# Early aggregation in both halves, larger loads, three groups normalised on GpSimd, and a reordered end

**Profile.** How to read it: one execution, slowest core, us unless ns; L and a number is a source line. 1 busy time by engine, 2 the same in 40 slices (tenths; PEclk the granted TensorE clock), 3 DMA queues, 4 the chain that set the end, 5 groups by cost and what they waited for, 6 DMA issues and landing times.

```text
span 386.7 us, 9985 instructions; the slowest of 8 cores (382.6 to 386.7 us)
## 1 busy us (share of the span) xinstructions
PE 331.8 (86%) x3956; PEld 215.1 (56%) x3956; DVE 318.8 (82%) x702; ACT 292.4 (76%) x581; POOL 239.1 (62%) x256
## 2 busy tenths in 40 slices
PE   2702246999999999999999999979999999999982
PEld 2601112444554554554554554537899999999971
DVE  0798999699889889889888888876889888988893
ACT  1034798499998998989899576433899999999992
POOL 1533276269786886877778665530367666676792
PEclk9865586799999999999999999999999999999998
DMA  7999995055656555555555655567499999999435
GB/s 190 310 327 335 323 322 162 4 115 100 93 89 87 95 87 86 93 88 88 93 88 88 92 88 89 103 177 241 148 285 289 314 298 306 304 304 305 153 133 211
DMA packets 40238, 68.67 MB, mean 178 GB/s; under 512 B 2656, under 2 KB 19552, under 8 KB 40192
## 3 DMA queue, kind: packets, MB, share of 16 engines
q1 hardware_dynamic: 40144, 67.92, 67.7%
q0 software_dynamic: 48, 0.13, 0.1%
HBM read 51.13 MB, written 16.90 MB: 176 GB/s over the span
## 4 chain that ended last, share of the span: by engine, by line
PE 50%; ACT 23%; DMA 14%; DVE 6%; issue 4%; SPq 1%; POOL 0%; DVEq 0%
PE ps L1076 14%; DMA x_image<-x_dram 14%; PE ps L1077 14%; PE ps L1078 14%; ACT sq L863 11%; ACT kv L889 10%; PE ps L1106 6%; ACT ostd L860 2%; DVE orstd L630 2%; DVE stats L414 1%; DVE obn L622 1%; SPq L353 1%; PE ps L1061 1%; DVE sq L617 0%; DVE u L502 0%
## 5 line engine op out<-in xcount | busy, mean ns | idle before, releaser
L1076 PE MATMUL ps<-wkv_hi,x_image 128*128 128x496 f16 x256 | 96.7, 378 | 7.0 <-POOL x_image L970 6.3
L1077 PE MATMUL ps<-wkv_lo,x_image 128*128 128x496 f16 x256 | 96.3, 376 | 0.0
L1078 PE MATMUL ps<-wkv_hi,x_image 128*128 128x496 f16 x256 | 96.3, 376 | 0.0
L522 DVE TENSOR_TENSOR kv<-ps,kvtab 128x992 f32<-128x992 f32 x63 | 74.9, 1190 | 24.1 <-PE ps L1078 23.5
L809 ACT ACTIVATE sq<-kv 128x992 f32<-128x992 f32 x63 | 65.1, 1033 | 26.3 <-DVE kv L522 25.1
L546 DVE TENSOR_REDUCE ssum<-sq 128x32 f32<-128x992 f32 x63 | 71.1, 1130 | 0.0
L1125 PE MATMUL ps<-sq,x_image 128*128 128x256 f16 x256 | 69.8, 273 | 0.2 <-DVE sq L601 0.2
L1127 PE MATMUL ps<-sq,x_image 128*128 128x256 f16 x256 | 69.8, 273 | 0.0
L1126 PE MATMUL ps<-sq,x_image 128*128 128x256 f16 x256 | 69.8, 273 | 0.0
L986 POOL TENSOR_TENSOR kv<-kv,factor 128x512 f32<-128x512 f32 x63 | 66.0, 1048 | 4.9
L992 POOL TENSOR_TENSOR x_image<-x_image,kv 128x1024 f32<-128x1024 f32 x23 | 54.2, 2357 | 23.0 <-ACT kv L889 11.3
(11 more groups left out here) (144 smaller groups left out, 467.8 us busy)
## 6 DMA issues: line engine op xcount, KB each, us to landing
x_image<-x_dram SPq DMA_DIRECT2D x57, 512.0 KB, 11.8
kvtab<-vrow_dram SPq DMA_DIRECT2D x64, 248.0 KB, 5.2
y_dram<-x_image SPq DMA_DIRECT2D x23, 512.0 KB, 4.8
kv<-x_dram SPq DMA_DIRECT2D x4, 512.0 KB, 7.9
y_dram<-kv SPq DMA_DIRECT2D x4, 512.0 KB, 5.8
kvtab<-x_dram SPq DMA_DIRECT2D x3, 512.0 KB, 5.9
y_dram<-kvtab SPq DMA_DIRECT2D x3, 512.0 KB, 4.0
y_dram<-x_image SPq DMA_DIRECT2D x4, 256.0 KB, 3.3
```

The lines of the kernel that those rows point to most:

```text
L522: dve.tensor_tensor(kept_places(kv[q][:]), heads(kv_ps[p % KVPS]), heads(kvtab[p % TABR][:, :, 0:KV]), ALU.add).then_inc(kv_evac, 1)
L1076: pe.matmul(out, hi(c, g)[:, px], wkv_hi[:, c, :], start=c == 0, stop=False)
L1077: pe.matmul(out, hi(c, g)[:, px], wkv_lo[:, c, :], start=False, stop=False)
L1078: return pe.matmul(out, lo(c, g)[:, px], wkv_hi[:, c, :], start=False, stop=c == CH - 1)
```

**Timings so far.**

| what | before |
|---|---|
| median of 3 runs | 387.19 us (387.1 to 388.03) |
| profiled execution, its own time | 388.46 us |
| span of its slowest core | 386.7 us (cores 382.6 to 386.7) |
| PE busy | 331.8 us (86%) |
| DVE busy | 318.8 us (82%) |
| ACT busy | 292.4 us (76%) |
| POOL busy | 239.1 us (62%) |
| DMA packets | 40238, 68.67 MB |

**Computes.**

```python
# x: (8, 256, 128, 128) f32; n = 128*128 pixels, 8 heads of 32 channels
u  = group_norm(x, G=32, eps=1e-5)                # over 8 channels x 128 x 128 pixels
xs = tokens(u)                                    # (b, n, 256)
q  = (xs + pos) @ Wq.T + bq                       # pos: sine embedding, rows and columns
k  = layer_norm((xs + pos) @ Wk.T + bk, per head) * gK + bK
v  = layer_norm(xs @ Wv.T + bv, per head) * gV + bV
scores = einsum('bhnd,bhne->bhde', k, v) / n      # 32x32 per head
out = layer_norm(2 * (q @ scores), over 256 channels) * g_ln + b_ln
return x + image(out)
```

**Patch.**

- Loads take four groups each (8 KB a row), with loads of two and one group at the end of each half; before, all took two.
- The first 28 groups' statistics are aggregated ahead in both halves (before, in half 1 alone), and the group variance is one instruction in place of two.
- Groups 3, 7 and 11 of half 0 are normalised by GpSimd in four instructions each, not by VectorE in one; 13 groups are early, not 14.
- The fillers ahead of half 1's group sums are 17, from 60 finished groups, not 14 from 56; four filler products follow, not one.
- At the last pairs the scores 58 and 59 move out of the last projection, the last squares go ahead of ScalarE's root of the pair before, VectorE sums that pair after it has evacuated the last, and the last factors lie in PSUM. The two closing products of zeros are gone.
- The first tile of the last stage begins with the high parts of the matrix, and the matrix's three parts lie in three other banks.
- At the end, groups 29 and 30 are finished and stored by halves, in turn with the last group's steps.

```diff
-LGROUPS = 2
-LOADS = CH * GROUPS // LGROUPS
+LGROUPS = 4
 LQ = 8
-EARLY = 14
+EARLY = 13
 LATE = 3
-DVE_EARLY_AT = {4: 3, 8: 7, 12: 11}
+POOL_EARLY = (3, 7, 11)
 FIRST_PART = 28
+def _loads():
+    sizes = [[4] * 7 + [2, 1, 1], [4] * 5 + [2] * 5 + [1, 1]]
+    return [(c, sum(sizes[c][:i]), size) for c in range(CH) for i, size in enumerate(sizes[c])]
+LOADS = _loads()
...
-        m_ps = ps[:, 0:3, :].rearrange("p m (j d) -> p m j d", j=CH)
+        m_ps = [ps[:, i, :].rearrange("p (j d) -> p j d", j=CH) for i in (2, 6, 7)]
+        last_rstd_ps, last_factor_ps = (ps[:, 6, i * 2 * HEADS:(i + 1) * 2 * HEADS].rearrange("p (t h) -> p t h", t=2)
+                                        for i in range(2))
...
-                if g >= 2:
+                if 2 <= g < GROUPS - 1:
                     store(g - 2)
+            def store_half(g, c):
+                sp.dma_start(y_group[g][:, c, :], x_again(g)[:, c, :]).then_inc(last_stored, 16)
             last = GROUPS - 1
-            for c in range(CH):
-                sp.wait_ge(last_ready, c + 1)
-                sp.dma_start(y_group[last - 1][:, c, :], x_again(last - 1)[:, c, :]).then_inc(last_stored, 16)
+            sp.wait_ge(late_added, 1)
+            store_half(last - 2, 0)
+            sp.wait_ge(last_ready, 1)
+            store_half(last - 1, 0)
+            sp.wait_ge(last_ready, 2)
+            store_half(last - 1, 1)
+            sp.wait_ge(late_added, 2)
+            store_half(last - 2, 1)
             for b in range(2):
                 px = slice(b * GPIX // 2, (b + 1) * GPIX // 2)
                 sp.wait_ge(last_ready, CH + CH * (b + 1))
                 sp.dma_start(y_group[last][:, :, px], x_again(last)[:, :, px]).then_inc(last_stored, 16)
             sp.wait_ge(stored[0], (GROUPS // 2 - 1) * 16)
-            sp.wait_ge(stored[1], (GROUPS // 2 - 1) * 16)
-            sp.wait_ge(last_stored, (CH + 2) * 16)
+            sp.wait_ge(stored[1], (GROUPS // 2 - 2) * 16)
+            sp.wait_ge(last_stored, (2 * CH + 2) * 16)
...
+            def half_stats(c, groups):
+                for g in groups:
+                    for n, (half, first, size) in enumerate(LOADS):
+                        if (half, first) == (c, g):
+                            dve.wait_ge(loaded[n % LQ], (n // LQ + 1) * 16)
+                    dve.bn_stats(stats[:, c, g, :], xr[:, c, g, :]).then_inc(stats_done, 1)
...
-                from_part = stats[:, c].rearrange("p g s -> p (g s)")
-                if c == 1:
-
-                    dve.wait_ge(part_placed, 1)
-                    from_part = from_part[:, FIRST_PART * 6 - 3:GROUPS * 6]
+                dve.wait_ge(part_placed, c + 1)
+                from_part = stats[:, c].rearrange("p g s -> p (g s)")[:, FIRST_PART * 6 - 3:GROUPS * 6]
                 dve.memset(spacer[:], 0.0)
                 dve.bn_aggr(mv[:, c, :], from_part).then_inc(gn_dve, 1)
-            def aggregate_part():
-
-                dve.wait_ge(stats_done, GROUPS + FIRST_PART)
+            def aggregate_part(c):
...
-                dve.tensor_tensor(gsq[:, i], gdev[:, i], gdev[:, i], ALU.mult).then_inc(gn_dve, 1)
-                dve.wait_ge(gn_dve, 8 * c + 4)
-                dve.tensor_tensor(gvar[:, i], gsq[:, i], mv[:, c, 1:2], ALU.add).then_inc(gn_dve, 1)
+                dve.wait_ge(gn_dve, 7 * c + 2)
+                dve.tensor_scalar(gvar[:, i], gdev[:, i], gdev[:, i], mv[:, c, 1:2], ALU.mult, ALU.add).then_inc(gn_dve, 1)
...
-            def early_normalise(g):
-
-                if g >= U0R:
-
-                    wait_first_half(dve, g - U0R)
-                dve.wait_ge(gn_dve, 8)
-                rows = rowshift[:, g * GTILES:(g + 1) * GTILES]
-                dve.scalar_tensor_tensor(u0[g % U0R][:].rearrange("p (r w) -> p r w", w=W),
-                                         xr[:, 0, g, :].rearrange("p (r w) -> p r w", w=W), grstd[:, 0:1],
-                                         rows.unsqueeze(2).broadcast_to([P, GTILES, W]), ALU.mult, ALU.add
-                                         ).then_inc(u0_dve, 1)
...
+            def last_inverse(p):
+                dve.wait_ge(std_ready, p + 1)
+                std = kv[p % KVR][:].rearrange("p t (a h d) -> p t a h d", a=2, d=DK)[:, :, :, :, NR]
+                dve.reciprocal(last_rstd_ps, std[:, :, 0, :])
+                dve.reciprocal(rstd_of(p, 1), std[:, :, 1, :]).then_inc(inverse_ready, 1)
             def scale_last_v(p):
                 dve.wait_ge(inverse_ready, p + 1)
-                dve.tensor_tensor(factor_of(p), rstd_of(p, 0), rstd_of(p, 1), ALU.mult).then_inc(last_factor, 1)
+                factors = last_factor_ps
+                dve.tensor_tensor(factors, last_rstd_ps, rstd_of(p, 1), ALU.mult).then_inc(last_factor, 1)
                 dve.wait_ge(last_factor, 1)
                 v = kv[p % KVR][:, :, C:2 * C].rearrange("p t (h d) -> p t h d", d=DK)
                 for t in range(2):
-                    dve.tensor_tensor(v[:, t], v[:, t], factor_of(p)[:, t].unsqueeze(2).broadcast_to([P, HEADS, DK]), ALU.mult
+                    dve.tensor_tensor(v[:, t], v[:, t], factors[:, t].unsqueeze(2).broadcast_to([P, HEADS, DK]), ALU.mult
...
                 inverse(p - 2)
                 sum_squares(p - 1)
-                sum_squares(p)
                 evacuate_tiles(p + 1)
                 inverse(p - 1)
+                sum_squares(p)
+                sum_tiles(p + 1)
                 inverse(p)
-                sum_tiles(p + 1)
-                inverse(p + 1)
+                last_inverse(p + 1)
                 scale_last_v(p + 1)
...
+                output_before_last(g - 1, 0)
                 inverse_half(1)
-
-            def output_before_last(g):
+                output_before_last(g - 1, 1)
+            def output_before_last(g, c):
                 dve.wait_ge(t_ready, g + 1)
                 dve.wait_ge(x_biased, CH)
-                for c in range(CH):
-                    xg = x_again(g)[:, c, :]
-                    dve.scalar_tensor_tensor(xg, t_ps[g % 2][:, c, :], cols[:, 3, c:c + 1], xg, ALU.mult, ALU.add
-                                             ).then_inc(last_ready, 1)
+                xg = x_again(g)[:, c, :]
+                dve.scalar_tensor_tensor(xg, t_ps[g % 2][:, c, :], cols[:, 3, c:c + 1], xg, ALU.mult, ALU.add
+                                         ).then_inc(last_ready, 1)
...
+            aggregate_part(0)
+            half_stats(0, range(FIRST_PART, FIRST_PART + 2))
+            place_part(0)
+            half_stats(0, range(FIRST_PART + 2, GROUPS))
             group_mean(0)
-            half_stats(1, range(0, 1))
+            half_stats(1, [0])
             group_var(0)
-            half_stats(1, range(1, 2))
+            half_stats(1, [1])
             group_scale(0)
-            for i in range(2, GROUPS // LGROUPS):
-                half_stats(1, range(i, i + 1))
-                if i in DVE_EARLY_AT:
-                    early_normalise(DVE_EARLY_AT[i])
-                if i == FIRST_PART // LGROUPS - 1:
-                    aggregate_part()
-                if i == FIRST_PART // LGROUPS:
-                    place_part()
+            half_stats(1, range(2, FIRST_PART))
+            aggregate_part(1)
+            half_stats(1, range(FIRST_PART, FIRST_PART + 2))
+            place_part(1)
+            half_stats(1, range(FIRST_PART + 2, GROUPS))
...
+                if g == GROUPS - 1:
+                    square_tiles(p + 1)
...
                     act.activation(ostd[:, i, two], omv[:, i, two, 1], ACT.Sqrt, bias=eps[:, 2:3]).then_inc(last_std, 1)
-                    if b == 0:
-                        gain_bias(g - 2, [0])
+                    gain_bias(g - 2, [b])
                     act.wait_ge(last_rstd, b + 1)
                     for t in (2 * b, 2 * b + 1):
                         ins = act.activation(z[i][:, t, :], z[i][:, t, :], ACT.Copy, scale=orstd[:, i, t:t + 1])
                     ins.then_inc(z_last, 1)
-                    if b == 0:
-                        gain_bias(g - 2, [1])
...
+            def early_normalise(g):
+                if g >= U0R:
+                    pool.wait_ge(lo0_early, g - U0R + 1)
+                pool.wait_ge(gn_dve, 7)
+                for t in range(GTILES):
+                    row, px = g * GTILES + t, slice(t * W, (t + 1) * W)
+                    ins = pool.tensor_scalar(u0[g % U0R][:, px], xr[:, 0, g, px], grstd[:, 0:1], rowshift[:, row:row + 1],
+                                             ALU.mult, ALU.add)
+                ins.then_inc(u0_pool, 1)
+            early_normalise(POOL_EARLY[0])
             for g in range(EARLY):
                 early_low(g)
+                if g + 3 in POOL_EARLY[1:]:
+                    early_normalise(g + 3)
...
+            def late_residual(g, c):
+                pool.wait_ge(late_w, c + 1)
+                pool.wait_ge(reloaded[g % NRE], (g // NRE + 1) * 16)
+                xg = x_again(g)[:, c, :]
```

(127 more changed lines are left out.)

25 lines of the change are left out of this document (8 added, 17 removed).

**Estimate beforehand.** TensorE was taken to bind 71 to 254 us and ScalarE 268 to 376 us, both unchanged. Savings of 2.6, 0.8 and 1.5 us sum to 4.9: 382.3, rounded up to 382.6 us for larger loads, range 380.4 to 385.2.

**Outcome.** Change in run time: -1.4%.

The changed kernel took 382.06 us (median of 4 runs, 381.69 to 382.43), the kernel before 387.14 us beside it: a ratio of 0.986, with a 95% interval of 0.985 to 0.987, or 5.1 us less. The profiled execution took 381.69 us.

What follows compares the result with a forecast made beforehand.

Steps and rivals of the forecast that it cites:

- three places: Start of half 1, around the mix, and end of the kernel: savings of 2.6, 0.8 and 1.5 us.
- the reason for the earlier aggregate: End of load: without VectorE's 1.45 us normalisation, half the last statistics and with ScalarE ahead, aggregation some 2 us earlier.
- the reason for the shorter chain behind it: Behind the group sums: one variance instruction of about 0.2 us replaces two of 0.54 and 1.07, so 1.4 less.
- the size of the end: Last stores: by halves, early ones leave before 380.6 us and the last about 1.7 us earlier; 1.5 us counted.
- 17 fillers from a later start: Ahead of half 1's group sums: may delay them one or two microseconds, part returning as faster clock in first projections.
- the rival: Start of half 1: fillers take 7.1 us, hold sums until 68.8 us, ends gain nothing: 389.0 us; slower given 0.04.
- Around the mix: Last pairs, mix and first tile of the last stage: 0.8 us less in all.
- the step on the evacuation: Last pairs: reordering mostly moves work under VectorE, which stays full, so little comes of the earlier last projection.
- the factor: Around the mix: the factor's 0.64 us shrinks by about 0.3.
- the zero products: Around the mix: the change to the closing products of zeros gives 0.2 us.
- the first tile: Start of the last stage: the first tile's four early products, from 263.45 us, give about 0.4 us.

Runs made afterwards that it cites:

- the start alone: Kernel before with only larger loads, statistics aggregated ahead, GpSimd for three groups, one-instruction variance and 17 fillers from 60 groups: 384.75 us, ratio 0.9933.

**Why the prediction was right.**

It named 382.6 us within 380.4 to 385.2, and 382.06 us was measured. Its three places were the right ones, as each was measured by putting it alone into the kernel before. Three of its steps missed on the way, the reason for the earlier aggregate, the reason for the shorter chain behind it and the size of the end, and they did not spoil the sum.

- **The main cause is the start of the second half, with 2.6 us of the 5.1, next to the end of the kernel with 2.0.** The prediction had 2.6 us there; that the two agree to a tenth is luck, as the interval is 2.0 to 3.2 us. With the start's changes alone the kernel took 384.75 us, ratio 0.9933. It is made of two things. First, the chain from the group sums to the first low part of half 1, for which the first projection waits, shrank from 4.5 to 2.9 us, and as the earlier aggregate was lost again to the fillers, that leaves the low part 1.7 us earlier (1.3 us with the start alone). Before, two additions of GpSimd ran beside this chain until 67.1 to 67.8 us, and VectorE stalled at them on every core: on four in the variance, whose two instructions took 1.4 to 2.2 us in place of 0.3, on the other four in the first normalisation, which took 1.53 us in place of 0.73. In the changed kernel GpSimd's early additions have ended by 65.1 us, both stalls are gone, and the chain takes 2.9 us on every core. Second, the first projections ran at a granted clock of 1.00 (2.4 GHz) on all the cores, where six of eight had begun at 0.50 (1.2 GHz). Up to the evacuation of the last pair but one they took 178.4 us on each core in place of 178.4 to 180.2, so 1.0 us less on the mean. These two give 2.3 of the 2.6 us; the other 0.3 us is a stall of TensorE in the last projection of the kernel before (1.3 us on one core), of open cause, that the start's changes may have nothing to do with. What kept the clock up was not isolated. From its first filler to the projections TensorE had no wait over 0.3 us in the changed kernel, where it had waited 1.1 to 5.1 us ahead of the sums; but one core of before waited 3.0 us there and kept the clock.
- **The reason given for an earlier aggregate was wrong.** The step said that VectorE lagged in part because it normalised a group for 1.45 us. VectorE's aggregate of half 1's statistics did come 2.1 us earlier, as said. But with those groups put back on VectorE it came only 0.3 to 0.7 us later: VectorE had most of that time free while it waited for a load. The 1.45 us were those of one core, where the instruction ran beside a GpSimd addition; on most cores it took 0.73 us. What fits the rest is the larger loads with small ones at the end and the shorter last step, which were not separated.
- **The variance was credited with what GpSimd gave.** The step took 1.4 us off for one instruction in place of two. The instruction does not stall: alone in the kernel before it took 0.27 us on all eight cores, also beside a GpSimd addition, and the chain shrank from 4.5 to 3.7 us on the mean. But two cores then met the same additions in the normalisation, and the time of the kernel showed no gain (ratio 1.0036). In the changed kernel GpSimd was done before the variance began on the four slowest cores, so there two instructions would have taken about 0.35 us (an estimate from the 0.16 us each took on the cores of before that did not stall, and the start of one behind the other), and the one saves 0.1. Why GpSimd's early additions end 2.7 us earlier on the mean (64.7 us in place of 67.4), by one early group less or by the larger loads, was not separated.
- **The fillers cost what was feared, and most of it for nothing.** The step said that 17 fillers from a later start may hold the sums by one or two microseconds and return part of it as clock. They held them by 2.0 us, nearly all that the earlier aggregate had won (from aggregate to sum 0.5 before, 2.4 after). With the 14 fillers of before in the changed kernel the sums followed after 0.5 us and the kernel took 380.65 us, ratio 0.983, 1.1 us less than with 17. So the rival, in which the fillers eat everything (389.0 us), had its mechanism but not its size: they ended at 65.3 us and not at 68.8, as they began at 58.6 us, not at 61.7.
- **Around the mix the sum was right, and so was the step on the evacuation.** The step counted 0.8 us from the factor (0.3), the zero products (0.2) and the first tile (0.4), which add up to 0.9, and nothing from an earlier last evacuation, as VectorE stays full. Alone, these changes gave 0.7 us (ratio 0.9982), with an interval from almost nothing to 1.4 us. By the traces it is 0.6 us: 0.4 ahead of the mix and 0.2 behind it, so the first tile gave half of its term. The last evacuation came 1.0 us earlier, because VectorE's sum of the pair before it (1.13 us) moved behind it, and the last root came only 0.1 us earlier. The factor shrank by 0.5 us, more than counted, but most of that was lost, as the last scores then waited for GpSimd's scaling of the pair before.
- **The end was mis-sized: 1.5 us counted, 2.0 us in the time and 2.35 us in the trace.** With the end's changes alone the kernel took 385.51 us, ratio 0.9948, and its last stretch 8.8 us in place of 11.2. The queue was freed as said; besides, the second root of the last group came 1.7 us behind the first in place of 2.3, as ScalarE no longer does a whole group's gain and bias ahead of it.

The Trainium skill, in "SBUF — State Buffer", section "SBUF: two separate sides", states that VectorE with two SBUF inputs and a GpSimd instruction that reads SBUF exclude each other for a whole instruction. The trace agrees: a single-column instruction with two SBUF inputs that takes 0.16 us took 1.09 us on a core of the kernel before, and ended as GpSimd's addition beside it ended. In "TensorE: Matmul & The Clock Gate", section "HAM oscillation — how this bites in real kernels", the Trainium skill states that waits between bursts of products bring the engine back to the lower clock. The trace agrees in part: on core 0 of the kernel before the granted clock was 0.50 from 66 to 72 us, after a wait of 1.5 us for VectorE, but core 4, which waited 3.0 us in the same place, stayed at 1.00.

**What to carry to other kernels.**

When several waits meet at one point, shortening one moves the point only to the next: compare the moment when each input is ready on every core, here aggregate and fillers, and retune the work that was sized against the old wait. When an instruction moves across the event that two stretches meet at, measure the two together: here the sum of one pair moved behind the last evacuation, which made one stretch look 1.0 us better and the next 0.4 us worse. On a serial chain that nothing overlaps, look at tiny instructions with long durations; here two on single columns cost up to 2.2 us, more than three times a whole group's statistics (0.65 us). Then look at what runs beside them: an instruction that does not stall only hands the stall to the next one, if the other engine's work is still there. And order the last stores by when each half is ready, so that the queue is idle when the last result arrives.

**What the runs showed that was not expected.**

- The stall of the variance was a race: 1.4 to 2.2 us on four cores and 0.3 to 0.4 us on the other four, within one execution, by whether the chain arrived before or after GpSimd's addition. An instruction with scalar operands in its place took 0.27 us beside such an addition. But on the four cores that escaped, the first of two normalisations of 128x256, which also has scalar operands, took 1.21 us beside GpSimd's next addition, and 0.41 us without one.
- Half clock at the start of the projections also differed by core: up to the last pair but one, 180.2 us on one core and 178.4 us on another. With VectorE's stalls and the half clock gone, the spans of the eight cores lie within 1.8 us in place of 4.1 us.
- On three cores of the kernel before TensorE lost 0.5 to 1.3 us in the last projection, with nothing in the profile that it waited for; it did not come in the profiled executions of the start alone and of the changed kernel. Its cause is open.
- Loads of 8 KB rows moved data at much the same rate as those of 4 KB: on core 0, 321 against 323 GB/s from 40 to 50 us.
